# Weight splits moved forward and between groups of two 8-expert layers, and routing exponentials as ratios of silus

### Which function is being tuned?

```python
x = L0_attn_x                                       # 16 sequences x 256 tokens x 128
x = x + 0.5 * moe8(layernorm(x))                    # 8 experts, the best one of each token, 128 -> 512 -> 128, exact gelu
x = x + attention(layernorm(x))                     # causal softmax attention, 16 heads of 8
x = x + 0.5 * moe8(layernorm(x))                    # the same weights again
x = x + 0.5 * moe32(layernorm(x))                   # softmax over 32 experts and 8 zero experts, best 6
x = x + linear_attention(layernorm(x))              # elu+1 keys, decaying memory
x = x + 0.5 * moe32(layernorm(x))                   # the same weights again

# routing in moe32
scores = softmax(x @ classifier_weight.T)
topk_idx = top_k(scores + e_score_correction_bias, 6)
topk_w = scores[topk_idx] * 2.5
```

### Which lines change?

Weights are split at other places, in smaller phases: w1 after the first half's routing, b2, b1 and w2 after the second half's, and wv with cw, wqk, wd, wg and wu each after a given group of the expert loops (`SPLIT_AT`). The loads of wqk, wd, wg and wu are issued by ScalarE after given groups (`FETCH_AT`) instead of by SyncE, b1 has a staging buffer of its own, and ones16 is loaded before w1. In the interleaved section exp(z) is formed, up to a sign that the normalisation takes out, as silu(z)/silu(-z): the shifted logits are made at most -1 (after scaling), ScalarE computes two silus, and VectorE a reciprocal and a product.

```diff
--- before.py
+++ after.py
@@ -110,8 +110,8 @@
         R = sb("R", [P, REGION // 4])
 
 
-        big = [R[:, R.shape[1] - U0 * P:], sb("stage_b", [P, U1 * P])[:, :]]
-        FILLS = [[("w1",), ("w2",), ("b1",)], [("wr", "b2", "wv", "bv2", "cw"), ("bqk2", "wqk"), ("wd",), ("wg",), ("wu",)]]
+        big = [R[:, R.shape[1] - U0 * P:], sb("stage_b", [P, U1 * P])[:, :], sb("stage_c", [P, E0 * P])[:, :]]
+        FILLS = [[("w1",), ("w2",)], [("wr", "b2", "wv", "bv2", "cw"), ("bqk2", "wqk"), ("wd",), ("wg",), ("wu",)], [("b1",)]]
         stage, fill_of = {}, {}
         for buf, fills in zip(big, FILLS):
             before = None
@@ -124,8 +124,9 @@
                 assert at <= buf.shape[1]
                 before = names
 
-        SPLIT_PHASES = [["wr"], ["w1", "b2", "wv", "bv2", "cw", "w2", "bqk2", "wqk", "b1"], ["wd", "wg", "wu"]]
-        split_stage = {1: 0, 2: 1}
+        SPLIT_PHASES = [["wr"], ["w1"], ["b2", "b1", "w2"], ["wv", "bv2", "cw"], ["bqk2", "wqk"], ["wd"], ["wg"], ["wu"]]
+        SPLIT_AT = {(0, 1): 3, (0, 4): 4, (0, 7): 5, (0, 10): 6, (1, 2): 7}
+        FETCH_AT = {(0, 2): ("bqk2", "wqk"), (0, 5): ("wd",), (0, 8): ("wg",), (1, 0): ("wu",)}
         SPLIT_ORDER = sum(SPLIT_PHASES, [])
 
 
@@ -223,17 +224,14 @@
 
 
         LOAD_GROUPS = {"first": ["wr", "b2", "wv", "bv2", "cw", "rows_lo", "br"],
-                       "ff0": ["rank", "tile_no", "before", "block_ones"],
-                       "at": ["neg_qlo", "neg_klo", "wo0", "bo0", "pick", "mask_rhs", "mask_lhs", "ones16"],
+                       "ff0": ["rank", "tile_no", "before", "ones16", "block_ones"],
+                       "at": ["neg_qlo", "neg_klo", "wo0", "bo0", "pick", "mask_rhs", "mask_lhs"],
                        "ff1": ["eb"],
                        "la": ["wq1", "wk1", "wv1", "wo1", "bq1", "bk1", "bv1", "bo1", "decay"],
                        "qk": ["bqk2", "wqk"]}
         group = {n: g for g, names in LOAD_GROUPS.items() for n in names}
-        LOADS = ["w1", "rank", "tile_no", "before", "block_ones", "neg_qlo", "neg_klo", "wo0", "bo0", "pick",
-                 "mask_rhs", "mask_lhs", "ones16", "eb", "wq1", "wk1", "wv1", "wo1", "bq1", "bk1", "bv1", "bo1", "decay",
-                 "w2", "bqk2", "wqk", "b1",
-                 "wd", "wg", "wu"]
-        LATE_LOADS = ["wg", "wu"]
+        LOADS = ["rank", "tile_no", "before", "ones16", "block_ones", "w1", "b1", "neg_qlo", "neg_klo", "wo0", "bo0", "pick",
+                 "mask_rhs", "mask_lhs", "eb", "wq1", "wk1", "wv1", "wo1", "bq1", "bk1", "bv1", "bo1", "decay", "w2"]
         x_v = t["x"].rearrange("(t p) d -> p t d", p=P)
         out_v = out.rearrange("(t p) d -> p t d", p=P)
         sx_v = [t[f"sorted_x{n}"].rearrange("(j p) d -> p j d", p=P) for n in range(2)]
@@ -259,7 +257,7 @@
                 if c == 0:
                     for n in LOAD_GROUPS["first"]:
                         sp.dma_start(dest(n), t[n]).then_inc(load_sem(n), 16)
-            sp_weights(sp, [n for n in LOADS if n not in LATE_LOADS])
+            sp_weights(sp, LOADS)
 
         def sp_weights(sp, names):
             for n in names:
@@ -267,9 +265,9 @@
 
                     split_ready(sp, *fill_of[n])
                 sp.dma_start(dest(n), t[n]).then_inc(load_sem(n), 16)
-                if n == "before":
+                if n == "w1":
                     sp_zero(sp, 0)
-                if n == "block_ones":
+                if n == "b1":
                     sp_zero(sp, 1)
 
         def sp_zero(sp, n):
@@ -278,6 +276,12 @@
             for g in range(GROUPS_T):
                 sp.dma_start(sx_v[n][:, g * CHUNK_T:(g + 1) * CHUNK_T, :],
                              zeros[:, :].rearrange("p (j d) -> p j d", d=ROW)).then_inc(S(f"sorted_zero{n}"), 16)
+
+        def act_fetch(act, names):
+
+            split_ready(act, *fill_of[names[0]])
+            for n in names:
+                act.dma_start(dest(n), t[n]).then_inc(load_sem(n), 16)
 
         def act_split(act, phase):
             if phase == 0:
@@ -662,6 +666,10 @@
                     if k == 1 and g + 2 <= last:
                         high(g + 2)
                 outputs(g)
+                if (n, g) in SPLIT_AT:
+                    act_split(act, SPLIT_AT[n, g])
+                if (n, g) in FETCH_AT:
+                    act_fetch(act, FETCH_AT[n, g])
 
         def f0_dve(v, n):
             G0 = 2 * n * GROUPS_T
@@ -690,6 +698,8 @@
                     parts(g + 1, k)
                     if k == 1 and g + 2 <= last:
                         low(g + 2)
+                if (n, g) in SPLIT_AT:
+                    dve_split(v, SPLIT_AT[n, g])
 
         def f0_stats_dve(v, s, n, k):
 
@@ -795,9 +805,12 @@
             elif o == 2:
                 settled(v, "route")
 
-                v.tensor_tensor(lg, logits, bc(r4[:, 0, :]), ALU.subtract).then_inc(S("f1_shift"), 1)
+                v.scalar_tensor_tensor(lg, logits, -1.0 / INV_A, bc(r4[:, 0, :]), ALU.add, ALU.subtract).then_inc(S("f1_shift"), 1)
+            elif o == 4:
+                v.wait_ge(S("f1_exp"), p + 1)
+                mark("route", v.reciprocal(rb, rb))
             elif o == 5:
-                v.wait_ge(S("f1_exp"), p + 1)
+                settled(v, "route")
                 mark("route", v.tensor_reduce(r4[:, 1, :], ra, AX.X, ALU.add))
             elif o == 6:
                 settled(v, "route")
@@ -842,6 +855,9 @@
                 v.wait_ge(S("p1_logits"), XH_DONE + p + 1)
                 logits = PS[:, MISC, 0:CHUNK_T * E1T].rearrange("p (k e) -> p k e", e=E1T)
                 mark("route", v.tensor_reduce(r4[:, 0, :], logits, AX.X, ALU.max))
+            elif o == 4:
+                settled(v, "route")
+                mark("route", v.tensor_tensor(ra, ra, rb, ALU.mult))
             elif o == 5:
                 settled(v, "route")
                 mark("route", v.reciprocal(r4[:, 2, :], r4[:, 1, :]))
@@ -880,7 +896,8 @@
                 act.activation(XH[:, cols(c)], PS[:, MISC, :], ACT.Copy).then_inc(S("p1_xh"), 1)
             elif o == 3:
                 act.wait_ge(S("f1_shift"), p + 1)
-                act.activation(ra, lg, ACT.Exp, scale=INV_A).then_inc(S("f1_exp"), 1)
+                act.activation(ra, lg, ACT.Silu, scale=INV_A)
+                act.activation(rb, lg, ACT.Silu, scale=-INV_A).then_inc(S("f1_exp"), 1)
             elif o == 12:
                 act.wait_ge(S("f1_wT_ps"), p + 1)
                 if p > 1:
@@ -1707,8 +1724,6 @@
             sp_loads(sp)
             for kind, n, q in plan:
                 if kind == "ff0":
-                    if n == 1:
-                        sp_weights(sp, LATE_LOADS)
                     f0_sp(sp, n)
             f1_sp(sp)
             sp.wait_ge(S("stored"), 16 * CHUNKS)
@@ -1735,11 +1750,10 @@
             act_split(act, 0)
             for s, (kind, n, q) in enumerate(plan):
                 if kind == "ff0":
-                    first_act(act, n, 0)
-                    first_act(act, n, 1)
-                    for phase, at in split_stage.items():
-                        if at == n:
-                            act_split(act, phase)
+                    for half in range(2):
+                        first_act(act, n, half)
+                        if n == 0:
+                            act_split(act, 1 + half)
                     f0_act(act, n)
                     if n == 0:
                         la_setup_act(act)
@@ -1766,9 +1780,8 @@
                         load_quarter(2 * half + 1)
                     first_dve(v, s, n, half)
                     f0_route_dve(v, n, half)
-                for phase, at in split_stage.items():
-                    if at == n:
-                        dve_split(v, phase)
+                    if n == 0:
+                        dve_split(v, 1 + half)
                 f0_dve(v, n)
                 if n == 0:
                     la_setup_dve(v)
```

### What did one profiled run look like?

How to read it: one execution, slowest core, us unless ns; L and a number is a source line. 1 busy time by engine, 2 the same in 40 slices (tenths; PEclk the granted TensorE clock), 3 DMA queues, 4 the chain that set the end, 5 groups by cost and what they waited for, 6 DMA issues and landing times.

```text
span 1419.4 us, 28036 instructions
## 1 busy us (share of the span) xinstructions
PE 1155.6 (81%) x9480; PEld 680.3 (48%) x9480; DVE 1015.5 (72%) x2461; ACT 735.4 (52%) x1221; POOL 680.7 (48%) x821
## 2 busy tenths in 40 slices
PE   1119995898999997417996889999999999999998
PEld 1117773466565664305775335454554444545443
DVE  5735554788888886554455778878878888888875
ACT  1223332354555554213333667777776676766664
POOL 4750141472333333472060786656655555565664
PEclk9999996898999997557999899999999999999999
DMA  7160110000000000024121533433333333433343
GB/s 240 37 217 24 33 53 15 15 18 1 2 1 0 0 0 2 6 72 139 31 54 31 127 118 107 115 102 102 116 111 109 106 105 107 115 112 114 128 133 100
DMA packets 90739, 107.15 MB, mean 75 GB/s; under 512 B 13806, under 2 KB 54512, under 8 KB 89980
## 3 DMA queue, kind: packets, MB, share of 16 engines
q1 hardware_dynamic: 86524, 97.19, 22.6%
q0 software_dynamic: 4096, 8.40, 2.1%
HBM read 88.76 MB, written 16.78 MB: 74 GB/s over the span
## 4 chain that ended last, share of the span: by engine, by line
PE 42%; DVE 19%; issue 19%; POOL 9%; ACT 7%; DMA 2%; SPq 2%; POOLq 0%; DVEq 0%; ACTq 0%
PE PS L1064 4%; POOL R L1642 4%; PE PS L1066 4%; PE PS L1065 4%; PE PS L587 3%; PE PS L575 3%; DVE PS L1191 3%; DVE R L1203 2%; PE PS L571 2%; PE PS L1087 2%; PE PS L1089 2%; PE PS L1088 2%; POOL R L1144 2%; PE PS L577 2%; PE PS L589 2%
## 5 line engine op out<-in xcount | busy, mean ns | idle before, releaser
L1144 POOL TENSOR_TENSOR R<-R 128x512 f16<-128x512 f32 x256 | 297.6, 1163 | 227.0 <-ACT R L1129 226.3
L1191 DVE SCALAR_TENSOR_TENSOR PS<-PS,R 128x512 f32<-128x512 f32 x256 | 177.1, 692 | 103.3 <-ACT R L1123 53.2
L1129 ACT ACTIVATE R<-R 128x512 f16<-128x512 f32 x256 | 160.6, 627 | 144.8 <-DVE R L1203 144.4
L1203 DVE TENSOR_TENSOR R<-PS,R 128x512 f32<-128x512 f32 x256 | 174.7, 683 | 5.6 <-POOL R L1144 2.1
L1123 ACT ACTIVATE R<-PS 128x512 f32<-128x512 f32 x256 | 150.7, 589 | 42.0 <-PE PS L1066 40.4
L488 POOL DMA_INDIRECT R<-sorted_y,pos x64 | 62.1, 970 | 159.1 <-DMA sorted_y<-R 144.9
L1457 ACT ACTIVATE R<-PS 128x768 f32<-128x768 f32 x128 | 103.6, 809 | 57.0 <-PE PS L1340 55.4
L642 ACT ACTIVATE R<-PS 128x512 f32<-128x512 f32 x96 | 57.3, 597 | 139.2 <-PE PS L577 127.7
L1087 PE MATMUL PS<-R,wd_hi 128*128 128x512 f16 x256 | 98.0, 383 | 29.9 <-POOL R L1144 28.8
L1639 POOL TENSOR_TENSOR carrier<-minus_half 128x1 f32<-128x1 f32 x128 | 25.2, 197 | 196.7 <-ACT R L1457 196.3
L679 DVE CAST R<-R 128x512 f16<-128x512 f32 x96 | 43.8, 456 | 105.1 <-PE PS L589 97.9
(11 more groups left out here) (287 smaller groups left out, 3186.5 us busy)
## 6 DMA issues: line engine op xcount, KB each, us to landing
R<-routed SPq DMA_DIRECT2D x512, 128.0 KB, 3.0
R<-sorted_x SPq DMA_DIRECT2D x12, 512.0 KB, 6.6
sorted_y<-R SPq DMA_DIRECT2D x24, 256.0 KB, 2.3
R<-in_w SPq DMA_DIRECT2D x2, 2048.0 KB, 9.3
sorted_x<-zeros SPq DMA_DIRECT2D x12, 256.0 KB, 4.6
X<-in_x SPq DMA_DIRECT2D x4, 512.0 KB, 4.9
out<-X SPq DMA_DIRECT2D x8, 256.0 KB, 3.2
sorted_x<-R,pos POOLq DMA_INDIRECT x64, 2.2
```

Source lines behind the costliest of these rows:

```text
L1129: act.activation(h_hi[:, (u - 1) % H_BUF, :], t2[:, (u - 1) % 2, :], ACT.Copy).then_inc(S("f1_hi"), 1)
L1144: g.tensor_tensor(h_lo[:, u % H_BUF, :], t2[:, u % 2, :], h_hi[:, u % H_BUF, :], ALU.subtract).then_inc(S("f1_lo"), 1)
L1191: v.scalar_tensor_tensor(PS[:, 2 + b, :], PS[:, 2 + b, :], INV_A, gate[:, u % G_BUF, :], ALU.mult, ALU.mult)\
L1203: v.tensor_tensor(t2[:, b, :], PS[:, 2 + b, :], w_rows[:, u % W_BUF, :], ALU.mult).then_inc(S("f1_t2"), 1)
```

### How fast was the old version?

| what | value |
|---|---|
| median of 3 runs (lowest, highest) | 1422.25 us (1419.78, 1423.93) |
| profiled execution: own time, span | 1421.14 us, 1419.4 us |
| TensorE busy | 1155.6 us (81%) |
| VectorE busy | 1015.5 us (72%) |
| ScalarE busy | 735.4 us (52%) |
| GpSimd busy | 680.7 us (48%) |
| first 8-expert layer | 0 to 222 us |
| attention | 222 to about 570 us |
| second 8-expert layer | to 758 us |
| interleaved section | 758 to 1419 us |
| mean granted TensorE clock, 600 to 646 us | 0.50 of full |
| ACT_TABLE_LOAD at the routing exponential (L883) | 16, 1283 ns each |

### What was predicted before the run?

The prediction took TensorE to be waiting, not the limit, at the start of the two 8-expert layers, behind VectorE's weight splits and loads. Its terms: 1422 - 23 - 19 + 2 - 8 = 1374 us, range 1360 to 1390.

### Did it help?

Run time went down by 3.3%.

The changed kernel takes 1375.57 us (median of four runs, 1374.24 to 1378.67) against 1422.51 us. The ratio is 0.9674, with a 95% interval of 0.9655 to 0.9694: it is faster, by 46.9 us.

The account below looks back on a forecast made before the run.

Parts of the forecast that it names:

- First layer: Start of the first 8-expert layer: first casts at 74.5 us against 97.7, so 23 us off the path.
- the earlier ones16: First layer's routing: the earlier load gives back about 4.3 us for the moved w1 split, so routing still ends near 65.
- SyncE's blocked queue: Start of the first layer: loads waiting for splits hold SyncE's queue, so first sorted rows move only at 89.8 us.
- Second layer: Start of the second 8-expert layer: rows wait only for routing, casts start near 627 instead of 646.3, 19 us gained.
- Group loops: Inside the group loops: splits meet a VectorE busy 64 of 124 us, charged at 2 us lost.
- Interleaved section: Interleaved section: 12 us gained from table loads, 4 lost to added VectorE work, 8 us net gain.
- sixteen dropped pairs of table loads: Interleaved section: stretches with an Exp lose about 0.75 us of TensorE each, 12 us gained in all.
- VectorE's reciprocal and product: Interleaved section: a 128x160 reciprocal and product go to a VectorE 84% busy, 4 us lost.
- The strongest counter-case: Splits inside loops stall TensorE, its clock falls to 0.50, added VectorE work outweighs table loads: 1428 us; chance of slower 0.02.

### Why the time came out as predicted, and which terms were wrong

The forecast was 1374 us (1360 to 1390), and 1375.57 us was measured. The main cause of the gain is that TensorE no longer waits for weight splits ahead of the two group loops of the 8-expert layers: its first expert matmul comes 22.8 us earlier in the first layer, and the way from there to that of the second is 17.9 us shorter, 40.7 of the 46.4 us between the two traces. With the exponential kept and only the splits moved the kernel took 1379.93 us, with the silu ratios alone 1415.95 us, and the kernel before 1422 us.

First layer: the forecast was that TensorE's first casts come 23 us earlier, once w1 is split between the two halves and the sorted rows no longer wait. It held, at 22.8 us, with its reason. Before, routing ended at 65 us and a series followed it on the path: w1 low part (4.4), load of w2 (8.5), w2 high part (3.6), w2 low part (4.4), then wqk's splits, and only at 89.8 the load of sorted rows. After, only b2, b1 and w2's low part are left, 65.7 to 73.9, and the cast follows at 75. With the w1 split alone put back behind the routing, the cast came 8.3 us later (the kernel took 1383.48 us); with only the load of ones16 put back (a constant that the first half's routing needs), 6.2 us later (1379.84 us). The forecast that the earlier ones16 pays for the w1 split between the halves was right: the totals are copied at 25.7 us instead of 30.0, and routing ends at 65.5 as before. That SyncE's blocked queue held TensorE was only part of it: in the kernel with the late w1 split the queue issued the sorted rows at 66 us, and TensorE still started at 82. The last 8 us (22.8 - 8.3 - 6.2) weren't tried by themselves. In the chain of the kernel before, 3 us of bqk's and wqk's splits and 7 of issue and load of the sorted rows follow w2's low part, and they are gone from the changed one.

Second layer: the forecast was 19 us, since the sorted rows would wait only for the routing once wd, wg and wu are split elsewhere. The gain came (17.9 us from the one layer's first expert matmul to the other's), but that step missed by about 2 us. Routing ends at 601.9, but the rows landed at 603.8, because the first half's last scatter took until 599.75 and their load 4 us more; and TensorE's transposes come after that. GpSimd's scatters are now what starts this loop. With wd, wg and wu split ahead of this loop again the first expert matmul came at 628.4 instead of 609.05, and the kernel took 1393.1 us.

Group loops: the forecast charged 2 us for the splits between groups. They cost nothing that shows. In the first layer, whose loop takes four of the five, it was 129.4 us from the first expert matmul to the first matmul of the attention before, and 129.6 after. With the splits there but the exponential kept, the second layer's loop and what follows it up to the first gate matmul took 135.0 us, exactly as before. The 1.7 us that did appear behind the second loop belong to the silu ratios: without the reciprocal and the product this stretch took 135.2 us instead of 136.7. The first pass is routed there, and TensorE waits for the end of VectorE's routing, 5.57 us before and 7.35 us in the changed kernel, so what lengthens the routing lengthens the time.

Interleaved section: the forecast was 12 us gained by sixteen dropped pairs of table loads and 4 lost to VectorE's reciprocal and product. The net was right (7.5 against 8), and neither term was. With the reciprocal and the product left out, the kernel took 1363.32 us and its section 616.9 us, against 627.2 in the changed kernel and 634.7 with the exponential kept. So the dropped table loads are worth 17.8 us and the added VectorE work costs 10.3. Fifteen of the sixteen passes lie in the section, so it is 1.2 us a pass and not 0.75, and of the 21.9 us that the two instructions add in fifteen passes 47% end in the time, on an engine busy 174 of 200 us.

What both sizes miss is the same. The forecast took its 12 us from idle time of TensorE alone, and idle time did move nearly as both terms said: by 11.6 us (forecast 12) with the table loads, from 38.0 with the exponential to 26.4 with neither it nor the two instructions, and by 4.8 (forecast 4) with the two instructions, 31.2 against 26.4. The rest is busy time of TensorE as the profile counts it, 596.7, 595.8 and 590.3 us for the same number of matmuls, which the forecast put at nothing; what makes it isn't shown. The granted clock has little part in it: five kernels with the ratios took 626.7 to 627.3 us in this section, though 0.94 to 0.97 was granted in its first 65 us and 0.98 to 1.00 in about its last 115. The forecast also gave its 4 us without a price for either instruction: a reciprocal of 128x160 takes 1.14 us where the product takes 0.32. That two misses of 6 us each cancelled was luck.

The Trainium skill, "ScalarE: Activation LUTs", section "Table sets: the hidden batching unit", has the rule behind this part: batch activation calls by set, and not by function. The trace agrees: amid the silus of the units the silus of the routing carry no load of 1.28 us, and the Exp carried two.

The strongest counter-case, that splits inside the loops would stall TensorE and lower its clock, didn't come: the granted clock was 1.00 in the first layer's loop and 0.96 in the second's, in both kernels. The dip to 0.50 ahead of the second layer's loop stayed, 570 to 606 us now, and cost no part of the gain that shows: with the loop entered 19.35 us later, it took 136.8 us from its first expert matmul to the first gate matmul instead of 136.7.

### What carries over to other kernels?

Preparation that the next stage doesn't need yet belongs inside a loop whose engine has room, not ahead of the loop: VectorE took 10.6 us more inside a 125 us loop of TensorE, which got 0.2 us longer, while such work stood on the path between two stages before. Look also at whose queue the loads are in, since one load that waits for a split holds all loads behind it. When a function is replaced by others of one table set, price the arithmetic that joins them from its own rows: here the reciprocal and product gave back 10.3 of 17.8 us, and 1.5 more in the first pass, which is routed ahead of the section. A gain priced by the idle time of the engine that waits can be too small, as here, where TensorE's busy time fell with it.

### What did the runs show of the hardware?

A VectorE reciprocal of 128x160 float32 took 1137 to 1155 ns and the product of the same shape 0.32 us (the median of sixteen, of which one took 3.64); the reciprocal of 128x4 took 0.18. So the reciprocal is dear by the element, (1143 - 180) / 156 = 6.2 ns an element of a row.

While VectorE wrote the low part of w1 (30.57 to 34.99 us), a scatter of GpSimd that began beside it took 5.40 us, where most take 0.96:

```profile
30.57 4.42 DVE L301 SCALAR_TENSOR_TENSOR w_lo<-R,w_hi 128x4096 f16<-128x4096 f32 x1
```
```profile
30.68 5.40 POOL L484 DMA_INDIRECT sorted_x<-R,pos  x1 [6.88 <-DVE pos L467]
```

In the kernel with the w1 split put back behind the routing, the same scatter started at the same time without a split beside it, and took 1.22 us:

```profile
30.68 1.22 POOL L484 DMA_INDIRECT sorted_x<-R,pos  x1 [6.88 <-DVE pos L467]
```

There the slow ones stand beside the splits in their new places: 4.00 us at 62.39 (w1 from 61.13 to 65.56) and 4.86 at 78.10 (w2 from 77.70 to 82.12). In the changed kernel the split of w2 (69.42 to 73.83) has one of 5.94 us, from 68.72. The scatters end 0.8 to 1.1 us after the split. So it is the split that holds the scatter up.

The Trainium skill, "SBUF — State Buffer", section "Who interferes with whom", states that a VectorE instruction with two SBUF inputs contends with a GpSimd instruction that reads SBUF, over ports that the two engines share. The trace fits that: the split reads two SBUF tiles and the scatter reads its rows and positions from SBUF. Neither slow scatter of the changed kernel stands on its chain of waits.
